# Second attention of a four-stage block: values projected in the gated MLP's peak pass, probability sums on GpSimd, three score banks

**Profile.** How to read it: one execution, slowest core, us unless ns; L and a number is a source line. 1 busy time by engine, 2 the same in 40 slices (tenths; PEclk the granted TensorE clock), 3 DMA queues, 4 the chain that set the end, 5 groups by cost and what they waited for, 6 DMA issues and landing times. The chain is left out here.

```text
span 4120.4 us, 52141 instructions
## 1 busy us (share of the span) xinstructions
PE 3636.3 (88%) x18748; PEld 2539.7 (62%) x18748; DVE 2415.0 (59%) x4380; ACT 1571.0 (38%) x2591; POOL 1534.3 (37%) x1387
## 2 busy tenths in 40 slices
PE   6999999995799998079879999999966999999999
PEld 3444444442588876068645555555534999999998
DVE  4666766664555787866556666766636333333332
ACT  2444444442233675921224343444320332333331
POOL 2656666664211790000023334434325223323331
PEclk8999999996999999589979999999986999999999
DMA  3333333332354673564423343333344233333321
GB/s 121 88 107 99 100 84 101 108 84 79 122 177 175 211 249 121 200 225 163 159 84 82 104 113 102 102 84 106 93 142 148 49 92 95 95 80 89 91 54 26
DMA packets 226225, 474.45 MB, mean 115 GB/s; under 512 B 43184, under 2 KB 61488, under 8 KB 220720
## 3 DMA queue, kind: packets, MB, share of 16 engines
q1 hardware_dynamic: 194224, 378.83, 30.0%
q0 software_dynamic: 17920, 41.95, 5.5%
q10 hardware_dynamic: 13824, 50.34, 3.0%
HBM read 246.04 MB, written 132.12 MB: 92 GB/s over the span
## 5 line engine op out<-in xcount | busy, mean ns | idle before, releaser
L417 ACT ACTIVATE a_probs<-a_pst 128x512 f32<-128x512 f32 (+3 forms) x1024 | 462.2, 503 | 977.0 <-PE a_pst L936 514.8
L673 DVE TENSOR_REDUCE a_negmax<-a_pa 128x2 f32<-128x1024 f32 x256 | 313.8, 1226 | 255.3 <-PE a_pa L919 254.8
L936 PE MATMUL a_pst<-a_q_stack,a_k_stack 97*128 97x512 f32 (+3 forms) x1024 | 375.1, 429 | 27.3 <-issue 14.6
L548 POOL TENSOR_TENSOR a_acc<-a_acc,a_probs 128x512 f32<-128x512 f32 x256 | 321.4, 1288 | 147.4 <-ACT a_probs L417 147.4
L670 DVE CUSTOM_DVE_ANT_0 a_pa<-a_pa,a_mask_row 128x384 f32<-128x384 f32 (+2 forms) x512 | 225.3, 482 | 251.3 <-PE a_pa L919 250.7
L936 PEld LDWEIGHTS a_pst<-a_q_stack,a_k_stack 97*128 97x128 f32 x1024 | 183.4, 193 | 259.0 <-ACT a_probs L417 163.2
L2479 PE MATMUL e_ph<-e_xt_hi,e_w_hi 128*128 128x320 f32 x1024 | 317.3, 310 | 1.5 <-issue 1.5
L2479 PE MATMUL e_ph<-e_xt_lo,e_w_hi 128*128 128x320 f32 x1024 | 317.2, 310 | 0.0
L2479 PE MATMUL e_ph<-e_xt_hi,e_w_lo 128*128 128x320 f32 x1024 | 317.1, 310 | 0.0
L2143 POOL DMA_INDIRECT out<-e_out,e_target_i x80 | 130.0, 1625 | 466.5 <-DVE e_out L2379 319.7
L2401 DVE TENSOR_TENSOR e_g_lo<-e_g,e_g_hi 128x640 fp32r<-128x640 f32 x128 | 106.0, 828 | 332.1 <-ACT e_g_hi L2241 332.1
(11 more groups left out here) (275 smaller groups left out, 9063.7 us busy)
## 6 DMA issues: line engine op xcount, KB each, us to landing
b_raw<-up_raw SPq DMA_DIRECT2D x96, 512.0 KB, 4.1
a_q_stack<-a_qk_hi SPq DMA_DIRECT2D x512, 64.0 KB, 2.0
a_k_stack<-a_qk_hi SPq DMA_DIRECT2D x512, 64.0 KB, 2.0
e_raw<-in_w SPq DMA_DIRECT2D x16, 2048.0 KB, 9.7
gate_raw<-f_out ACTq DMA_DIRECT2D x48, 512.0 KB, 2.6
f_work<-gate_raw SPq DMA_DIRECT2D x96, 256.0 KB, 4.3
up_raw<-f_out ACTq DMA_DIRECT2D x48, 512.0 KB, 4.2
a_ctx_raw<-in_ctx_t SPq DMA_DIRECT2D x16, 1024.0 KB, 7.8
```

The costliest lines, as they stand in the source:

```text
L417: act.activation(probs[:, k % 2, j, 0:(q1 - q0) * P], pst[:, n % NS, q0 * P:q1 * P], ACT.Exp, scale=SCALE).then_inc(s_exp, 1)
L548: pool.tensor_tensor(acc[:, j, :], probs[:, 0, j, :] if k == 1 else acc[:, j, :], probs[:, k % 2, j, :], ALU.add).then_inc(s_add_p, 1)
L673: dve.tensor_reduce(negmax[:, j:j + 2, q:q + 1], pa[:], AX.X, ALU.max).then_inc(s_max, 1)
L936: mm = pe.matmul(out[:, q0 * P:q1 * P], k_stack[0:NR, y % 2, j, k * P:(k + 1) * P], q_stack[0:NR, y % 2, j, q0 * P:q1 * P], start=True, st ...
```

**Timings so far.**

| what | value |
|---|---|
| time, median of 3 runs | 4137.2 us (4131.38 to 4138.76) |
| profiled execution: its time, its span | 4122.23 us, 4120.4 us |
| busy over the span: PE, DVE, ACT, POOL | 88%, 59%, 38%, 37% |
| 1650 to 1750 us (peak pass): PE, DVE, ACT, POOL busy of 100 us | 0, 89.1, 92.2, 0; granted clock 0.50; DMA share 0.58 |
| 2200 to 2800 us (second attention): PE busy of each 100 us | 93.5 to 96.2; granted clock 0.97 to 1.00 |
| the same stretch: DVE, ACT, POOL busy of each 100 us | 66 to 72, 39 to 41, 36 to 43 |
| the same stretch: query projections (L868, 4 x 3 products each) | 22 in 600 us |
| product with ones of a key tile, 4 heads (L960 `a_psm`): 384, 256, 128 queries | 0.85, 0.64, 0.43 us |
| first attention: POOL addition of probabilities (L548), 128x512 | 1288 ns |
| second attention: POOL L532 and L533 (turning), 128x512 each | 1279 ns each |
| start of the back half: ACT idle until the gate column has landed | 13.6 us |

**Reference program.**

```python
def _L0_ffn_ref(x, w_gate, w_up, w_down):            # act_qdq: one scale from the largest magnitude of the whole tensor
    x = act_qdq(x)
    up = act_qdq(x @ lpbq_dequant(w_up).T)
    gate = act_qdq(x @ lpbq_dequant(w_gate).T)
    sig = fixed_qdq_u16(jax.nn.sigmoid(gate))
    gate = act_qdq(gate * sig)
    o = act_qdq(gate * up)                            # needs max |gate * up| before the down product
    return o @ lpbq_dequant(w_down).T
def _L1_xattn_ref(query, key, value, Wq, bq, Wk, bk, Wv, bv, Wo, bo):   # key = value = ctx, 16 heads of 32
    q = apply_rope(proj(query, Wq, bq))
    k = apply_rope(proj(key, Wk, bk))
    v = proj(value, Wv, bv)
    scores = jnp.where(mask4, neg, jnp.einsum('bhqd,bhkd->bhqk', q * Dh ** -0.5, k))
    out = jnp.einsum('bhqk,bhkd->bhqd', jax.nn.softmax(scores, axis=-1), v)
    return out.transpose(0, 2, 1, 3).reshape(Bq, Sq, D) @ Wo.T + bo
x = x + tanh(g_xattn[0]) * _L0_xattn_ref(_layernorm(x), ctx, ctx, ...)
x = x + tanh(g_ffn[0]) * _L0_ffn_ref(_layernorm(x), ...)
x = x + tanh(g_xattn[1]) * _L1_xattn_ref(_layernorm(x), ctx, ctx, ...)
x = x + tanh(g_ffn[1]) * _L1_ffn_ref(_layernorm(x), ...)
```

**Modification.** Three things. (1) The values of the second attention (`ctx @ Wv.T`, 32 tiles) are made in the MLP's peak pass, stored to a DRAM buffer `v`, and loaded by the second attention, one batch element at a time into two buffers. ScalarE splits the context into high and low parts with GpSimd, takes the product out of PSUM and issues the stores. `RARE` goes from 12 to 3. (2) In the second attention GpSimd adds the probabilities of a group into `acc`, for the four heads at once, ScalarE copies the parts that only one key tile reaches, and one product with ones sums `acc`. (3) The bank of `a_psm` becomes a third score bank.

```diff
-    presum = not masked
+    loaded = v_in is not None
+    NV, NW = (2, 2) if loaded else (1, 3)
+    presum = True
...
-        v_sb = sb("v_sb", [P, ST, D])
+        v_sb = sb("v_sb", [P, NV, ST, D])
...
         def added(y, k, j):
+            if masked:
+                return s_add_p, y * 3 + max(k, 1)
...
-            if g == 0 and k in (1, 2):
+            if not loaded and g == 0 and k in (1, 2):
                 tiles.append(("v", b * ST + 1 + k))
...
+            def load_v(b):
+                if b == 1:
+                    sp.wait_ge(s_w_lo[K], 1)
+                if b >= 2:
+                    sp.wait_ge(s_pv, (b - 1) * G * ST)
+                sp.dma_start(v_sb[:, b % 2], v_in[b].rearrange("t p d -> p t d")).then_inc(s_v_in[b % 2], 16)
...
             def exponential(y, k, j):
...
-                if presum and y * ST + k >= 2:
+                if presum and y * ST + k >= 2 and not (masked and j):
                     act.wait_ge(*added(*divmod(y * ST + k - 2, ST), j))
...
+            def first_probs(y, k):
+                if k == 0 and y:
+                    act.wait_ge(s_sums, y)
+                act.wait_ge(s_exp, (y * ST + k + 1) * HG)
+                src, dst = (0, 0) if k == 0 else (2 * P, 3 * P)
+                act.activation(acc[:, :, dst:dst + P], probs[:, k, :, src:src + P], ACT.Copy).then_inc(s_first, 1)
...
                         exponential(y, k, 3)
+                        if masked and k < 2:
+                            first_probs(y, k)
                         if k == 0 and y:
                             take_out(y - 1)
...
+            def add_group(y, k):
+                q0, q1 = {1: (1, 3), 2: (2, 4), 3: (3, 4)}[k]
+                cut = slice(q0 * P, q1 * P)
+                if k > 1:
+                    pool.wait_ge(s_add_p, y * 3 + k - 1)
+                pool.wait_ge(s_first, 2 * y + min(k, 2))
+                pool.wait_ge(s_exp, (y * ST + k + 1) * HG)
+                pool.tensor_tensor(acc[:, :, cut], probs[:, 0, :, cut] if k == 1 else acc[:, :, cut],
+                                   probs[:, k % 2, :, 0:(q1 - q0) * P], ALU.add).then_inc(s_add_p, 1)
...
                         turn(2 * (y + 2) + Q)
+                    if masked:
+                        add_group(y, 1)
                     if rope and y:
                         normalise_heads(y - 1, 0)
                     if rope and y + 2 < NY:
                         turn(2 * (y + 2) + K)
+                    if masked:
+                        add_group(y, 2)
...                                       (add_group(y, 3) after normalise_heads(y - 1, 1..3))
 mlp_back:
-        RARE = 12
+        RARE = 3
+        NVT = B * ST
...
+        wv = [w[:, 2 * IT // 3:IT, :] for w in wd]
+        c_raw = x_new[:].rearrange("p t d -> p (t d)").rearrange("p (u d s) -> p u d s", u=2, d=DT)
+        pv = pd[:, 1]
...
+        SPLIT = [6 + m * 40 // (NVT - 1) for m in range(NVT)]
+        OUT = [n + 1 for n in SPLIT]
...
             for n in range(NR):
                 load(n)
+            sp.dma_start(x_new[:], wv_in).then_inc(s_wv, 16)
             sp.dma_start(gate_col[:], gate).then_inc(s_gate, 16)
...
+            def split(m):
+                act.wait_ge(s_ctx[m // 2 % 2], (m // 4 + 1) * 16)
+                if m >= 4:
+                    act.wait_ge(s_pv, m - 3)
+                act.activation(c_hi[:, m % 4], context_tile(m), ACT.Copy).then_inc(s_c_hi, 1)
+            def values_out(m):
+                act.wait_ge(s_pv, m + 1)
+                if m >= 2:
+                    act.wait_ge(s_v_store[m % 2], m // 2 * 16)
+                act.activation(v_new[:, m % 2, :], pv[:, m % 4, :], ACT.Copy).then_inc(s_v_new, 1)
+            def store_values(m):
+                act.wait_ge(s_v_new, m + 1)
+                act.dma_start(v_out[m // ST, m % ST], v_new[:, m % 2, :]).then_inc(s_v_store[m % 2], 16)
...
             for n in range(NPAIR):
...
+                for m in range(NVT):
+                    if SPLIT[m] == n:
+                        split(m)
                 if not signed(n):
                     silu_magnitude(n)
                     up_magnitude(n)
+                for m in range(NVT):
+                    if OUT[m] == n:
+                        if m:
+                            store_values(m - 1)
+                        values_out(m)
...
         def _(pool):
+            pool.wait_ge(s_wv_hi, 1)
+            pool.tensor_tensor(wv[1], x_new[:], f32(wv[0]), ALU.subtract).then_inc(s_wv_lo, 1)
+            for m in range(NVT):
+                pool.wait_ge(s_c_hi, m + 1)
+                pool.tensor_tensor(c_lo[:, m % 4], context_tile(m), f32(c_hi[:, m % 4]), ALU.subtract).then_inc(s_c_lo, 1)
...
         def _(pe):
+            for m in range(NVT):
+                pe.wait_ge(s_c_lo, m + 1)
...
+                for d in range(DT):
+                    for p, (l, part) in enumerate(((c_hi, 0), (c_hi, 1), (c_lo, 0))):
+                        mm = pe.matmul(pv[:, m % 4, :], l[:, m % 4, d, :], wv[part][:, d, :],
+                                       start=(d == 0 and p == 0), stop=(d == DT - 1 and p == 2))
+                mm.then_inc(s_pv, 1)
```

More of the change, by code:

```diff
@@ L53, in f32, with attention @@
     return ap.bitcast(F32)
-def attention(nc, layer, x_in, x_out, h_out, hmax_out, ctx_t, w_in, cols, bo_in, gate, consts):
+def attention(nc, layer, x_in, x_out, h_out, hmax_out, ctx_t, v_in, w_in, cols, bo_in, gate, consts):
     rope = masked = layer == 1
-    presum = not masked
+    loaded = v_in is not None
+    NV, NW = (2, 2) if loaded else (1, 3)
+    presum = True
     tag = f"a{layer}_"
@@ L87, in attention @@
         sem = stage_semaphores(nc, ctx, tag)
-        w_hi = sb("w_hi", [P, 3, DT, D], F32R)
-        w_lo = sb("w_lo", [P, 3, DT, D], F32R)
+        w_hi = sb("w_hi", [P, NW, DT, D], F32R)
+        w_lo = sb("w_lo", [P, NW, DT, D], F32R)
         wo = sb("wo", [P, DT, D])
@@ L187, in attention @@
         s_v_out = sem("s_v_out")
+        s_v_in = [sem("s_v_in0"), sem("s_v_in1")]
         s_stack = [sem("s_stack0"), sem("s_stack1")]
@@ L200, in attention @@
         s_add_v = sem("s_add_v")
+        s_first = sem("s_first")
         s_po_out = sem("s_po_out")
@@ L240, in attention @@
         SWAP = [(i + HD // 2) % HD for i in range(HD)]
-        raw_of = [att[:, 0:DT, :], v_sb[:],
+        raw_of = [att[:, 0:DT, :], v_sb[:, NV - 1],
                   probs[:].rearrange("p a j q -> p (a j q)")[:, 0:DT * D].rearrange("p (d q) -> p d q", d=DT)]
@@ L257, in fillers @@
                 tiles.append(("o", (b - 1) * ST + O_STEPS.index((g, k))))
-            if g == 3 and k >= 2 and ahead:
+            if not loaded and g == 3 and k >= 2 and ahead:
                 tiles.append(("v", (b + 1) * ST + k - 2))
             return tiles
-        order = [("t", t) for t in range(ST)] + [("qk", n) for n in range(4)] + [("v", t) for t in range(2)]
+        order = [("t", t) for t in range(ST)] + [("qk", n) for n in range(4)]
+        if not loaded:
+            order += [("v", t) for t in range(2)]
         for y in range(NY):
@@ L323, in _ @@
             load_x(0)
-            for m in range(3):
+            for m in range(NW):
                 sp.dma_start(raw_of[m], w_in[m]).then_inc(s_w[m], 16)
@@ L334, in _ @@
             to_stack(0)
+            if loaded:
+                load_v(0)
             load_ctx(1)
@@ L337, in _ @@
             maximum_rows(0)
+            if loaded:
+                load_v(1)
             for b in range(B):
@@ L349, in _ @@
                         store(o + g - 1)
+                    if loaded and g == 1 and 1 <= b < B - 1:
+                        load_v(b + 1)
                     if b and g == 0:
@@ L379, in context @@
                     act.wait_ge(s_qk, 2 * b * G)
-                    act.wait_ge(s_v, b * ST)
+                    if not loaded:
+                        act.wait_ge(s_v, b * ST)
                 act.activation(ctx_hi[:, d, :], ctx_raw[:, d, :], ACT.Copy).then_inc(s_ctx_hi, 1)
@@ L406, in values @@
                     act.wait_ge(s_pv, (n // ST * G - 1) * ST + n % ST + 1)
-                act.activation(v_sb[:, n % ST, :], bank("v", n), ACT.Copy).then_inc(s_v_out, 1)
+                act.activation(v_sb[:, 0, n % ST, :], bank("v", n), ACT.Copy).then_inc(s_v_out, 1)
             def exponential(y, k, j):
@@ L453, in _ @@
                 transposed(t)
-            act.wait_ge(s_w[2], 16)
-            act.activation(w_hi[:, 2], raw_of[2], ACT.Copy).then_inc(s_w_hi, 1)
+            if not loaded:
+                act.wait_ge(s_w[2], 16)
+                act.activation(w_hi[:, 2], raw_of[2], ACT.Copy).then_inc(s_w_hi, 1)
             act.wait_ge(s_const, NCONST)
@@ L462, in _ @@
                     turned(n)
-            for t in range(2):
+            for t in range(0 if loaded else 2):
                 values(t)
@@ L472, in evacuate @@
                     sums_out(y - 1)
-                if g == 0 and k in (2, 3):
```

(99 more changed lines are left out.)

**Estimate beforehand.** TensorE was taken to bound the second attention, ScalarE and VectorE together the peak pass. Terms: -112 us attention, +35 peak pass, -5 attention's start, sum -82 us, giving 4055 us, between 4010 and 4105 us.

**Outcome.** Slower: a run takes 2.8% more time than it did.

The changed kernel takes 4252.9 us (median of 4 runs, 4248.24 to 4255.41) against 4134.3 us before: a ratio of 1.0284, 95% interval 1.0268 to 1.0299. It is slower by 119 us; 4055 us was forecast. The profiled execution has a span of 4250.1 us, where it was 4120.4 us.

The account below looks back on a forecast made before the run.

Parts of the forecast that it names:

- "TensorE bounds the second attention", so 140 us leave it and 112 come back: Second attention: TensorE, busy 94 to 96%, sheds 4.4 us a group, 140 us in 32 groups; 112 us gained.
- The clock: Second attention: TensorE's clock taken as near 1.0.
- 3.5 us of the 4.4 remain after GpSimd's additions: Second attention, per group: 4.4 us off TensorE; GpSimd's additions and exponentials waiting for one leave 3.5 us gained.
- The wait for an addition: Second attention: exponentials of key tile 2 wait for a GpSimd addition that stands behind the turning of the queries.
- The peak pass, +35 us: MLP's peak pass: 35 us longer from signed pairs, splits, copies and value-tile waits, weights' load included.
- The term for the twelve more signed pairs: Peak pass: twelve more signed pairs free ScalarE of 26 us and give VectorE about 25 us.
- both engines end at 143 to 147 us busy: Peak pass: ScalarE and VectorE both end at 143 to 147 us busy, from 122.
- The attention's start, -5 us: Start of the second attention: a weight's loading and splitting go away, 5 us saved.
- The sentence for the other side: Rival: exponentials wait some 3 us a group, gain 20 us; half-clock tiles stretch peak pass 60 us: 4177 us; slower 0.05.

**Why the prediction was wrong.**

**The main cause.** The forecast's gain in the second attention did not come: the work taken off TensorE hardly shortened a group, and the additions put on GpSimd lengthened it. A group went from 27.92 to 29.96 us (+2.04, 65 us in 32 groups) where 3.5 us less was forecast, although TensorE had 4.4 us less to do in it by the forecast's count. Against a forecast gain of 112 us that is a miss of 177 us, of 198 us between the forecast 4055 and the measured 4252.9. The peak pass went from 128.0 to 184.4 us, +56 where +35 was forecast, a miss of 21. (Times of a group and of the pass are read from one profiled execution of each kernel; these executions lie within 12 us of the medians of their kernels.) With only the values moved and the sums left as they were, the kernel took 4159.3 us, so the new way of summing, its third score bank included, accounts for 94 of the 119 us of loss, and the values for 25. Of the summing's 94 us, 69 went away when GpSimd's additions were cut to 8 columns and all else was kept (4252.9 to 4184.4 us). The values' 25 us are 54 us lost in the peak pass less what the attention gained: 15 us in 32 groups by the two profiled executions, some 29 by the medians of the two kernels.

**"TensorE bounds the second attention", so 140 us leave it and 112 come back.** This step failed, and the outcome hangs on it. TensorE was busy 567 of 600 us at a clock of 0.98, but it was not alone in setting the time. With the values moved alone, 2.9 us of TensorE work a group gave 0.47 us by the profiled executions, some 0.9 us by the medians. Another 0.98 us (0.75 by the medians) came when the row maxima's transfer was issued ahead of 2 MB of loads, and 0.70 us more when 2.8 us of reciprocals were taken off VectorE and nothing off TensorE. By the program, the next group hangs on a round through several engines: the maxima pass through TensorE and VectorE in turn, then VectorE inverts and finishes the turning, ScalarE rounds, and beside that runs the transfer of the row maxima. The two gains show that the transfer and the reciprocals are on the path; that the whole round sets the time is argued, not shown. A busy share of 95% said that TensorE could not do much more, not that less of its work would shorten the round.

**What the filler had hidden.** Of the two value tiles at the end of each batch element, one ran while the row maxima were in flight. Without it TensorE stood 7.5 to 8.3 us there in most batch elements (3.0 us at most before). The prediction priced the tiles by their own length and did not ask what ended behind them.

**The clock.** It was taken as staying near 1.0. In the second attention (2200 to 2800 us) it went from 0.98 to 0.92 with the values moved, 0.94 with the transfer moved too, 0.83 with the whole change. After a stall of 8.0 us the next score took 0.66 us instead of 0.42. How much of the missing gain is clock and how much the round was not separated.

**3.5 us of the 4.4 remain after GpSimd's additions.** The direction was right, the size was wrong. The forecast took off 0.9 us a group for queueing and left out that VectorE slows down beside them: its turning went from 845 to 1688 ns and its low part from 940 to 1196, twice each a group, on the way to the next group's maxima. With the values moved and no such additions the turning took 1068 ns. With the additions cut to 8 columns it took 928 ns and a group 27.98 us: 2.0 us a group.

**ScalarE's waits.** The wait for an addition came as described (3.6 us a group). The wait for the product with ones, 6.8 us a group, was not forecast, and it mattered little: with ScalarE's first copy put later, so that no exponential stood behind it, a group took 29.54 instead of 29.96 us and the kernel 21 us less.

**The peak pass, +35 us.** The term for the twelve more signed pairs held by the durations: 25 us on VectorE. The forecast had both engines end at 143 to 147 us busy. ScalarE's durations add up to 138 us (the rounding of the weight took 1.9 us), VectorE's to 178, because 30 us of length were added by GpSimd's 32 low parts and the weights' one. Cutting the 32 to 8 columns took the pass from 184.4 to 166.5 us. So this term was too small by 21 us, and what it left out, the two engines holding each other up, is worth 18. TensorE did not stay at its lower level: it was granted 0.72 to 0.86 there, and ScalarE waited 29 us in all for a value tile; what that wait cost was not tested.

**The attention's start, -5 us.** This small term did not come: its preparation took 56.1 us instead of 54.9. The 27.3 us a group from which the forecast started, 22 query projections in 600 us, are 27.92 from start to start over 31 groups; the sum did not use them.

**The sentence for the other side** named 4177 us: the exponentials waiting some 3 us a group on GpSimd and the pass longer by 60 us. The wait was measured (3.6 us). The pass grew by 56 us, but not by the half clock and value tiles of 5.8 us that the sentence gave as the reason: TensorE was busy 112.5 us for 32 tiles, 3.5 us each, so this number was near by luck. The sum was too low by 76 us, since it still let 20 us come back from TensorE where 65 were lost.

**What to carry to other kernels.**

A busy share of 95% on one engine does not show that its work sets the time; look for the round that links one step to the next (here, as the program reads, maxima, turning, rounding, transfer), and for what ends behind the work that is to be taken out. Where work goes to an idle GpSimd, count for each VectorE instruction with two SBUF operands, or a scaling from SBUF, that it may wait out GpSimd's, and ask first whether VectorE is on the path. Before a filler is removed, move the transfers that it hid: here one line in the order of the queue was worth 24 us.

**What the runs showed of the hardware that had not been expected.**

- VectorE's addition of two SBUF tiles of 128x512 went from 845 to 1688 ns beside GpSimd additions of 128x1024; a subtraction with a PSUM operand stayed at 663 ns. VectorE's reciprocals stayed at 910 ns. GpSimd's own subtraction in the attention became longer too, 1385 to 1675 ns.
- An 8 KB transfer issued 0.6 us behind a 1 MB load, itself 0.5 us behind another, on the same queue landed after up to 8.4 us, against a median of 1.8 us. Issued ahead of them it landed after 4.7 us at most.
- The granted clock of 2200 to 2800 us was lower where TensorE stood longer in it: 0.98 with 33 us idle before the change, 0.95 with 39 us (transfer moved, reciprocals cut), 0.94 with 47, 0.92 with 71 (values moved alone), 0.87 with 82 (additions cut), 0.83 with 94 in the whole change.
